# ScalarE's eviction of projections one period later, its copy of score rows first, and three idle products on TensorE

**Trace summary.** The page is one execution under the profiler, slowest core; times in us unless marked ns, Lnnn a source line. Parts: engine busy times, 40 slices in busy tenths (PEclk is TensorE's granted clock), DMA queues, the critical chain, the costliest instruction groups (busy, mean ns, idle before and its releaser), DMA issues.

```text
span 415.4 us, 9313 instructions
## 1 busy us (share of the span) xinstructions
PE 326.1 (79%) x2362; PEld 291.6 (70%) x2362; DVE 242.2 (58%) x1003; ACT 245.1 (59%) x779; POOL 186.3 (45%) x204
## 2 busy tenths in 40 slices
PE   7397776979768754220499999999999999999990
PEld 4185655757657444110399999999999999899990
DVE  4226858696694688661045656556655666566650
ACT  3254574563754431000378888778877887888860
POOL 5601400246756548877034444444444444444441
PEclk9759779697796586555599999999999999999996
DMA  7943003067911001111111222222221211212100
GB/s 210 305 102 90 13 0 103 1 178 153 137 41 41 26 30 45 46 53 59 46 32 47 59 56 60 60 60 67 61 66 55 66 50 49 54 53 60 45 3 0
DMA packets 42231, 27.85 MB, mean 67 GB/s; under 512 B 5224, under 2 KB 40070, under 8 KB 42182
## 3 DMA queue, kind: packets, MB, share of 16 engines
q1 hardware_dynamic: 37222, 18.69, 18.4%
q0 software_dynamic: 4960, 8.58, 6.9%
HBM read 16.78 MB, written 12.23 MB: 70 GB/s over the span
## 4 chain that ended last, share of the span: by engine, by line
PE 57%; POOL 16%; issue 10%; ACT 6%; DVE 5%; DMA 3%; SPq 1%; POOLq 0%; ACTq 0%; DVEq 0%
PE at_ps L1150 21%; PE wh_ps L1129 17%; POOL sorted_rows L319 12%; PE wh_ps L1019 3%; PE at_ps L1148 3%; PE at_ps L1066 3%; POOL rstd L328 2%; ACT wh L381 2%; PE q_ps L1119 2%; PE q_ps L1058 1%; PE q_ps L1046 1%; ACT hid L501 1%; PE q_ps L1043 1%; DMA xt<-sorted_rows 1%; DVE rows L588 1%
## 5 line engine op out<-in xcount | busy, mean ns | idle before, releaser
L346 POOL DMA_INDIRECT out_x<-o_sb,xt x91 | 89.4, 982 | 120.6 <-DVE o_sb L952 119.6
L501 ACT ACTIVATE hid<-wh_ps,pair_w 128x128 f32<-128x128 f32 x364 | 103.7, 369 | 18.0 <-PE wh_ps L1129 17.8
L1150 PE MATMUL at_ps<-experts,hid 128*128 x728 | 111.1, 287 | 0.0
L1129 PE MATMUL wh_ps<-xnT,pair_w 128*128 128x128 f32 x728 | 98.6, 279 | 0.0
L1150 PEld LDWEIGHTS at_ps<-experts,hid 128*128 128x128 f32 x728 | 95.9, 192 | 2.5
L1129 PEld LDWEIGHTS wh_ps<-xnT,pair_w 128*128 128x128 f32 x728 | 90.1, 195 | 0.3
L319 POOL DMA_INDIRECT sorted_rows<-rows,pos x64 | 62.1, 971 | 42.5 <-DVE pos L756 25.1
L962 DVE COPY pair_w<-experts 128x258 f32 x182 | 54.1, 297 | 31.9 <-issue 19.9
L949 DVE SCALAR_TENSOR_TENSOR o_sb<-at_ps,xt 128x128 f32<-128x128 f32 x91 | 31.9, 351 | 66.5 <-PE at_ps L1150 65.8
L510 ACT ACTIVATE xn<-xt 128x128 f32<-128x128 f32 x91 | 44.4, 488 | 26.6 <-DMA xt<-sorted_rows 24.9
L1148 PE MATMUL at_ps<-experts,ones_bf 65*128 x182 | 40.9, 225 | 3.1 <-ACT hid L501 3.0
(11 more groups left out here) (170 smaller groups left out, 426.2 us busy)
## 6 DMA issues: line engine op xcount, KB each, us to landing
xt<-sorted_rows SPq DMA_DIRECT2D x91, 66.5 KB, 1.8
xin<-in_x SPq DMA_DIRECT2D x8, 512.0 KB, 4.6
adj_sb<-in_adj SPq DMA_DIRECT2D x8, 512.0 KB, 5.5
sorted_rows<-no_row SPq DMA_DIRECT2D x1, 1862.0 KB, 17.2
out_x<-o_sb,xt POOLq DMA_INDIRECT x91
experts<-in_L_ffn_W SPq DMA_DIRECT2D x1, 1024.0 KB, 6.8
experts<-in_L_ffn_W SPq DMA_DIRECT2D x2, 512.0 KB, 8.2
sorted_rows<-rows,pos POOLq DMA_INDIRECT x64, 2.3
```

What stands on the lines that cost most here:

```text
L346: nc.gpsimd.indirect_dma_start(out=out_v, out_offset=bass.IndirectOffsetOnAxis(ap=xt[:, n % XR, TOK:TOK + 1].bitcast(I32), axis=0), in_=o_ ...
L501: last = nc.scalar.activation(hid[:, n % WR, q, :], wh_ps[:, n % WR, q * P:(q + 1) * P], ACT.Gelu, bias=pair_w[:, n % WR, k, B1 + c:B1 + c ...
L1129: last = nc.tensor.matmul(wh_ps[:, n % WR, q * P:(q + 1) * P], pair_w[:, n % WR, k, c * P:(c + 1) * P], xnT[:, n % 2, :], start=True, stop ...
L1150: last = nc.tensor.matmul(at_ps[:, n % 2, cols], hid[:, n % WR, k * HC + c, :], experts[:, bass.ds(e, 1), W2C + c * P:W2C + (c + 1) * P], ...
```

**Old kernel.**

| what | us |
|---|---|
| runs shown (three) | 417.93, 420.98, 421.82; median 420.98 |
| profiled execution | 417.27 |
| its span, first to last instruction | 415.4 |
| mean granted TensorE clock, as a share of full speed | 0.853 |
| busy in the span: PE, DVE, ACT, POOL | 326.1, 242.2, 245.1, 186.3 |

**Task.**

```python
# graph attention, added to x
h = layernorm(x)
Wh = h @ W
s1, s2 = Wh @ a1, Wh @ a2
e = leaky_relu(s1[:, :, None] + s2[:, None, :], 0.2)
attn = softmax(where(adj > 0, e, NEG_INF), axis=2)
x = x + attn @ Wh
# mixture of experts, added to x
f = layernorm(x)
top2_vals, top2_idx = top_k(softmax(f @ gate_w + gate_b), 2)
for each expert: out += cw[:, e] * (gelu(f @ W1[e] + b1[e]) @ W2[e] + b2[e])
x = x + out
```

**Modification.** Three edits in the first stage:

- On ScalarE copy_wh(i+3), at the end of period i, becomes copy_wh(i+2) behind copy_probsT(i), which is the same eviction, one period later and earlier within it. The copy of score rows (copy_s) then stands first behind the mask. In period 0 copy_wh(2) stays where it was, and copy_wh(3) goes to period 1.
- On ScalarE make_mask(i+2) goes from behind copy_probsT(i) to the end of period i, behind copy_xT(i+3); in period 0 from ahead of copy_xT(2).
- On TensorE three idle products of 128 x 512 stand behind the transpose of the score columns, from group 2 on. All idle products now write the second half of q_ps in place of the first.

```diff
--- before.py
+++ after.py
@@ -462,12 +462,10 @@
                     copy_s(1)
                     copy_scores(1, 0)
                     copy_scores(1, 1)
-                    make_mask(2)
                     copy_xT(2, 0)
                     copy_xT(2, 1)
-                    copy_wh(2)
-                if 1 <= i and i + 2 < NG:
-                    make_mask(i + 2)
+                if i + 2 < NG:
+                    copy_wh(i + 2)
                 if i >= 2:
                     copy_rank(i - 2)
                 if i >= 1:
@@ -475,7 +473,8 @@
                 if i + 3 < NG:
                     copy_xT(i + 3, 0)
                     copy_xT(i + 3, 1)
-                    copy_wh(i + 3)
+                if i + 2 < NG:
+                    make_mask(i + 2)
             copy_rank(NG - 2)
             exp_router(NG - 1)
             copy_rank(NG - 1)
@@ -976,7 +975,7 @@
         def _(pe):
             def keep_busy(count):
                 for _ in range(count):
-                    nc.tensor.matmul(q_ps[:, 0:512], ones_bf[:, 0:P], ones_bf[:, :], start=True, stop=True)
+                    nc.tensor.matmul(q_ps[:, 512:1024], ones_bf[:, 0:P], ones_bf[:, :], start=True, stop=True)
 
             pe.wait_ge(filled, 1)
             keep_busy(10)
@@ -1034,6 +1033,8 @@
                     pe.wait_ge(rank_ready, g - 3)
                 nc.tensor.transpose(q_ps[0:32, 0:P], s_cols[:, :, :, :].bitcast(F32).rearrange("n h w g -> n (h w g)"),
                                     ident[:, :]).then_inc(s_done, 1)
+                if g >= 2:
+                    keep_busy(3)
                 pe.wait_ge(s_ready, g + 1)
                 pe.wait_ge(mask_ready, g + 1)
                 for h in range(2):
```

**After the run.** Run time went down by 3.1%.

The changed kernel takes 408.06 us (median of four runs, 403.99 to 408.61) where the kernel before takes 420.94 (four runs, 417.93 to 421.82): a ratio of 0.9691, with a 95% interval from 0.9622 to 0.9759. The profiled execution went from 417.27 to 403.99, its span from 415.4 to 402.1, the mean granted clock from 0.853 to 0.879.

A forecast was written before the change was run, and what follows sets the result against it. Bound: the second stage waits for GpSimd's fixed 43.5 us tail of stores after group 4's positions. Loop terms bring the last gate_sum from 147.54 to 136.76, 10.8 us earlier: 406.5 profiled, 410.2 by median, 408 named; range 402 to 416.

The forecast's parts named there:

- The bound: Second stage waits for GpSimd's stores of sorted rows; from group 4's first store a fixed tail of 43.5 us.
- VectorE's loop through rstd: First stage: VectorE's norms, GpSimd's rstd, then VectorE's gate_sum; 14.96 us in period 1, 15.30 in the next two.
- The eviction's new place: ScalarE, behind the copies of transposed probabilities: 4.5 us of room for 2.23 us, nothing paid, 2.3 us of cover left.
- The mask's place: ScalarE, end of period behind the xT copies, while TensorE projects: done by 4.5 us after gate_sum starts, 1.1 us of cover.
- The idle products: TensorE, where it waits for s_rows: three cost 0 to 0.1 us at full clock, some 0.7 at the lower.
- The loops by the clock: Between gate_sum starts: 14.5 us from period 4 to 5, 16.4 from 5 to 6; 13.4 each at full clock.
- G1: Start of VectorE's line 655 (gate_sum) in period 1, the number being the period; put at 60.3 us (59.7 to 62.6).
- The clock: TensorE's granted clock, mixed from period to period; may fall in 1.9 to 2.9 us idle before the projection; chance 0.58.
- rival C: TensorE's lower clock from before the fill in every period, loops 16.4 us: 414.4 to 418.1 us; chance 0.17.
- B: TensorE at full clock in all periods, 15.5 us earlier: 401.8 to 405.5 us; chance 0.15.
- D: Slower: TensorE's clock stays low in the projection too, loop 18.4 us: 422 to 426 us; chance 0.04.
- E: Loop not shortened, ScalarE's copy of s_rows still last; only the start's 2 to 4 us: 413.3 to 419; chance 0.06.

The follow-up runs named there:

- Experiment 4: The changed kernel with a second power of rstd's size on GpSimd ahead of rstd in periods 1 to 3, result unused: 417.19 us, ratio 0.9934.
- experiment 7: The changed kernel with the router's first steps behind VectorE's row sums and the router's exponent last on ScalarE: 403.78 us, ratio 0.9587.
- experiment 5: The eviction's move alone: the changed kernel without the three idle products and with the mask back ahead of the eviction: 408.99 us, ratio 0.973.
- experiment 3: The changed kernel with the mask back behind the copies of transposed probabilities, ahead of the eviction: 406.77 us, ratio 0.9655.
- experiment 1: The changed kernel without the three idle products: 409.25 us, ratio 0.9753.
- experiment 6: The changed kernel with 18 more idle products in period 5, behind the count of ranks: 404.28 us, ratio 0.9614.
- experiment 2: The kernel before with the three idle products added and nothing moved on ScalarE: 422.01 us, ratio 1.004.
- experiment 8: The changed kernel with both 18 more idle products in period 5 and the router's first steps behind the row sums: 400.37 us, ratio 0.95.

**Why the prediction was right.**

408 us was forecast and 408.06 measured, inside the range of 402 to 416, by the mechanism that was named. That it is met to 0.06 us is luck. The sum gave 10.8 us, so 406.5 for the profiled execution and 410.2 by the median, and 408 was named between them; measured are 13.3 by the profiles and 12.9 by the medians. The sum was some 2 us short, and errors of both signs stand in it. Point by point:

**The bound** was right: the tail of stores is 43.5 to 43.75 us in all ten profiles, and the second stage starts behind it.

**VectorE's loop through rstd** takes TensorE's place. Worked out at 14.96, 15.30 and 15.30 us, it measured 14.91, 15.32 and 15.53. Experiment 4 lengthened it by just the power added, experiment 7 took rstd out and shortened it. The waits were to be gone at the row sums and about 1.6 us for rstd; they are 0.79, 0 and 1.30 us at the row sums and 1.05, 1.98 and 0.58 for rstd. An idle VectorE before its row sums, named as a sign of being wrong, is thus there in two periods, and it isn't one, since the wait for rstd still follows. From fill to row sums 5.2 us was taken at full clock, and 5.26 measured (111.35 to 116.61).

**The eviction's new place** cost nothing, and its move is the gain (experiment 5). Its cover was sized too wide. The prediction had 2.3 us left "even with the mask's place unused"; its own rows give that with the mask's place used, and 1.2 without it. At full clock 0.27 us was left, since TensorE comes to the ranks sooner: attention before them takes 2.14 us there, where it took 4.04. That didn't matter, as experiment 3 shows, because the projection waits for the router's exponent anyhow.

**The mask's place** is covered, by 2.33 us in place of the 1.1 worked out.

**The idle products** were sized at 0.75 us from transpose to fill at full clock and 1.45 at the lower; they are 0.86 and 1.61. Their cost in the loop from G5 to G6 was put at 0.7 and is 1.07 (16.86 against 15.79 of experiment 1).

**The loops by the clock**: G4 to G5 was put at 14.5, as if the clock fell there; it held, and 13.61 stands near the 13.4 given for that case. G5 to G6 was put at 16.4 and is 16.86. G1 came at 59.12, below the 59.7 that was the early bound; in the profiles of experiments 3, 4 and 6, whose periods 0 differ little or not, it is 60.45 to 61.30, and the 60.3 named lies next to them. So part of the 12.2 us is this one execution's: up to G1 experiment 6 has the same code, and there the fill starts at 53.80, as worked out, and the clock falls at 57.5, while in the profile after the fill starts at 52.79 and attention keeps the full clock. The differences, -1.2 us at G1, 0.2 up to G4, -0.9 and 0.5 in the last two loops, sum to 1.4: group 4's store was due at 143.4 and came at 141.97. The last two partly cancel, which nobody foresaw: the clock held where it was put as falling.

**The clock** was put as mixed from period to period, and is (1.00, 0.78, 1.00, 0.70). The place named for its fall, TensorE idle before the projection, is where it fell in period 3: 2.81 us idle, the fall at 93.0, and the projection at 3.46. But that idle time was put at 1.9 to 2.9 us in each of periods 2 to 4, and is 1.24, 2.81 and 0.63. The 4.0 us that the prediction took from the row sums to G doesn't fit its own loop, which leaves 15.30 - 12.25 = 3.05; measured are 2.22, 3.14 and 1.76. (The fall before, read as 108.7, is at 108.58 by the earlier trace rows; only the 4.55 us, then 4.69, hangs on it.) The Trainium skill (TensorE: Matmul & The Clock Gate, HAM oscillation) tells of a loop that waits in every iteration and is throttled in every iteration; the waits of its example are longer than these three. The kernel before and the products alone agree (0.80 in each loop from G2 to G5), and the kernel after doesn't in every period, so rival C didn't come. B, full clock throughout, didn't come either; experiment 6 shows its last step.

**The rivals D and E** have nothing for them in the profile: the clock came back in every period, behind the projection (96.4) or in attention (103.3, 134.0), and s_rows no longer comes last.

Left open: what decides where the clock falls. In the profile after it held in the two loops with the short idle time before the projection (G2 to G3, G4 to G5), and fell in the one with the long (G3 to G4). But in that one it fell a second time, at 99.9, and in experiment 7, with 0.34 us of idle time before each projection, it still fell at 83.7 and 97.4 (0.87 to 0.88 in the three loops to G4), all three times while TensorE was working. In experiment 6, with the same code up to period 5, the loop from G3 to G4 has 0.89 in place of 0.78. And that the idle products help at all in the changed kernel is not shown, since their effect is within the noise.

**What to carry to other kernels.**

When an instruction is moved off a loop, look for the next loop before pricing the gain: here the periods could have gone from 17.04 to 12.8 us by TensorE's account, and VectorE's wait for one small GpSimd operation, hidden before under 3.3 us of idle time, held them at 15.3. Sum a loop around every engine, with the queue in front of each step. Idle products are to be tried one place at a time: 18 in a wait of 5.27 us brought a loop from 16.86 to 13.50 us (experiment 6), three in a wait of 2.46 us brought nothing, and at the lower clock they cost 1.4 us (experiment 2).

**What the runs showed that was not expected.**

The runs of one kernel spread by about 4 us. Each has one profile, so where its own spread lies can't be read; but the second stage, which no edit touched, differs by as much between the ten profiles. From the first store of results to the end it took 202.73 to 206.68 us: 203.98 before, 202.73 after, the shortest, and 206.68 in experiment 8. The start of the first stage differs too (G1 at 59.12 and 61.30 with the same code). Two lines of the waits in that stretch, of the kernel after and of experiment 8 (engine, line, waited for: us in total, times, longest):

```profile
ACT xn L509 <- DMA xt<-sorted_rows: 10.3, 11, 1.4
```

```profile
ACT xn L509 <- DMA xt<-sorted_rows: 17.6, 20, 2.5
```

The number of tiles whose load is late differs between the profiles. What makes them late wasn't tried. In experiment 8's profile the last store starts 5.8 us before that of the kernel after (178.94 against 184.72), while its span is only 1.8 us shorter, 400.3 against 402.1: the second stage, 3.95 us longer, has the rest. So the span of a single profile is a poor measure of a gain of this size here.
